# Relative-position rows with the heads innermost, and a score addition with keys outside and heads inside, in the last layer of a small language-model tower

## The diff under test

The relative rows lie with the heads innermost in `rpad`, in DRAM and in `relb`: [positions, heads] in place of [heads, positions]. Each partition's store and load is then one contiguous run (6,912 and 6,144 bytes) in place of 12 (576 and 512 bytes each), and the shift of one position is one of 12 floats. ScalarE's two copies read PSUM in the order position, group, head and write contiguously. VectorE's addition goes through keys outside and heads inside: `relb` is read contiguously, the scores in PSUM and the sums in `score` with a step of 128 floats between heads and 512 (PSUM) or 384 (`score`) between groups. `score` itself keeps its layout, and what follows is the same.

```diff
@@ ScalarE, relative_out
-                        src = ps_r_in.rearrange("p g (a j) -> p g a j", a=A)
-                        dst = rpad[b][:].rearrange("p (g a) j -> p g a j", g=G)
-                        act.activation(dst[:, :, :, 0:LPAD], src[:, :, :, 0:1].to_broadcast([128, G, A, LPAD]),
-                                       ACT.Copy)
-                        act.activation(dst[:, :, :, LPAD:LPAD + REL], src, ACT.Copy).then_inc(S["r_sb"], 1)
+                        src = ps_r_in.rearrange("p g (a j) -> p j g a", a=A)
+                        dst = rpad[b][:].rearrange("p j (g a) -> p j g a", g=G)
+                        act.activation(dst[:, 0:LPAD], src[:, 0:1].to_broadcast([128, LPAD, G, A]), ACT.Copy)
+                        act.activation(dst[:, LPAD:LPAD + REL], src, ACT.Copy).then_inc(S["r_sb"], 1)
@@ VectorE, add_relative
-                        dve.tensor_tensor(sc, psv, relb[b][:].rearrange("p (g a) k -> p g a k", g=G),
+                        heads_in = lambda x: x.rearrange("p g a k -> p k g a")
+                        dve.tensor_tensor(heads_in(sc), heads_in(psv), relb[b][:].rearrange("p k (g a) -> p k g a", g=G),
                                           ALU.add).then_inc(S["s_rd"], 1)
@@ buffers
-        rpad = two("rpad", [128, H, LPAD + REL])
-        relb = two("relb", [128, H, B])
+        rpad = two("rpad", [128, LPAD + REL, H])
+        relb = two("relb", [128, B, H])
@@ SyncE, store and load
-                        heads = rel_d[b][:, 0:HEADW * H].rearrange("t (h c) -> t h c", h=H)
-                        sp.dma_start(heads[:, :, 0:LPAD + REL], rpad[b][:]).then_inc(M_["rst"][b], 16)
+                        sp.dma_start(rel_d[b][:, 0:(LPAD + REL) * H], rpad[b][:].rearrange("p j h -> p (j h)"))\
+                            .then_inc(M_["rst"][b], 16)
...
-                        w = ROWW - 1
-                        src = rel_d[b].rearrange("t w -> (t w)")[B - 1:B - 1 + B * w].rearrange("(t w) -> t w", w=w)
-                        src = src[:, 0:HEADW * H].rearrange("t (h c) -> t h c", h=H)[:, :, 0:B]
-                        sp.dma_start(relb[b][:], src).then_inc(M_["rld"][b], 16)
+                        w = ROWW - H
+                        src = rel_d[b].rearrange("t w -> (t w)")[(B - 1) * H:(B - 1) * H + B * w]
+                        src = src.rearrange("(t w) -> t w", w=w)[:, 0:B * H]
+                        sp.dma_start(relb[b][:].rearrange("p k h -> p (k h)"), src).then_inc(M_["rld"][b], 16)
```

More of the change, by code:

```diff
@@ L1326, in behind @@
                 if 10 <= n <= 11:
-                    heads = rel_d[n - 10][:, 0:HEADW * H].rearrange("t (h c) -> t h c", h=H)
-                    sp.dma_start(heads[:, :, LPAD + REL:2 * B - 1], zrow[:].rearrange("p (h c) -> p h c", h=H))\
-                        .then_inc(rel_zero, 16)
+                    sp.dma_start(rel_d[n - 10][:, (LPAD + REL) * H:(2 * B - 1) * H], zrow[:]).then_inc(rel_zero, 16)
             pipeline(sp, ages, body, behind=behind)
@@ L1434, in tower @@
         E_ = {"posi2": sem("E_posi2")}
-        rpad = two("rpad", [128, H, LPAD + REL])
-        relb = two("relb", [128, H, B])
+        rpad = two("rpad", [128, LPAD + REL, H])
+        relb = two("relb", [128, B, H])
         def in_tiles(buf, width):
-            return buf[:].rearrange("p h s -> p (h s)")[:, 0:NT * width].rearrange("p (t n) -> p t n", n=width)
+            return buf[:].rearrange("p s h -> p (s h)")[:, 0:NT * width].rearrange("p (t n) -> p t n", n=width)
         fg, fr = in_tiles(relb[1], NODES), in_tiles(rpad[0], NODES)
@@ L1443, in tower @@
         prod = in_tiles(relb[0], LEAVES)
-        cT4 = [relb[0][:].rearrange("p h s -> p (h s)")[:, 1024 + 128 * p:1152 + 128 * p] for p in range(2)]
+        cT4 = [relb[0][:].rearrange("p s h -> p (s h)")[:, 1024 + 128 * p:1152 + 128 * p] for p in range(2)]
         fc = sb("fc", [128, NT, 32])
```

## What the kernel has to compute

```python
qkv = x @ qkv_w.T + qkv_b                      # -> q, k, v of 12 heads x 16
attn_scores = jnp.einsum('bhtd,bhsd->bhts', q, k)
rng = jnp.arange(Tx)                           # Tx = 128
rel_pos = jnp.clip(rng[None, :] - rng[:, None], -MAX_REL, MAX_REL) + MAX_REL   # MAX_REL = 16
rel_emb = rel_pos_emb[rel_pos]                 # 33 different rows
rel_scores = jnp.einsum('bhtd,tsd->bhts', q, rel_emb)
attn = jax.nn.softmax((attn_scores + rel_scores) * scale, axis=-1)
out = jnp.einsum('bhts,bhsd->bhtd', attn, v)
```

## Baseline

| | before |
|---|---|
| time, median of 3 | 1703.57 us (1697.69 to 1705.97) |
| the profiled execution | 1706.06 us, span 1704.2 us |
| PE busy | 1575.2 us (92%) |
| DVE busy | 1252.1 us (73%) |
| ACT busy | 1121.1 us (66%) |
| POOL busy | 807.2 us (47%) |
| DMA packets | 350675, 302.35 MB |
| DVE addition L729, all 64 | 112.5 us, 1757 ns each, idle before 68.7 us, of it DMA relb<-rel_d 63.6 us |
| DMA rel_d<-rpad x64 | 864 KB each |
| DMA relb<-rel_d x64 | 768 KB each, 5.2 us to landing |

### One profiled run, no edit

One profiled execution on the slowest core, in us unless ns is written; L12 is line 12 of the kernel. 1 busy time (PEld: TensorE's weight loads), 2 busy tenths in 40 slices (PEclk: granted clock), 3 DMA queues, 4 the chain that ended last, 5 costly groups with the idle time before them and its releaser, 6 DMA issues. The chain is left out here.

```text
span 1704.2 us, 58821 instructions
## 1 busy us (share of the span) xinstructions
PE 1575.2 (92%) x18950; PEld 1433.3 (84%) x18950; DVE 1252.1 (73%) x2845; ACT 1121.1 (66%) x3086; POOL 807.2 (47%) x1457
## 2 busy tenths in 40 slices
PE   4999999997479999999999999588999999999987
PEld 4888888886369999999999999477888888888873
DVE  5999999996875555555555555277899998888976
ACT  3999999995364334334333343287899999998961
POOL 5677777762022222322222322455677777766620
PEclk9999999999689999999999999689999999999987
DMA  3422222222117888888889888377788888888844
GB/s 93 104 72 71 72 73 70 73 67 54 54 56 217 259 258 257 254 259 257 254 258 256 258 255 224 97 195 200 205 226 227 223 223 223 224 217 218 224 121 148
DMA packets 350675, 302.35 MB, mean 177 GB/s; under 512 B 44669, under 2 KB 315730, under 8 KB 350610
## 3 DMA queue, kind: packets, MB, share of 16 engines
q1 hardware_dynamic: 333346, 263.01, 54.9%
q0 software_dynamic: 16032, 37.51, 8.9%
q10 hardware_dynamic: 1232, 1.00, 0.2%
HBM read 208.27 MB, written 93.15 MB: 177 GB/s over the span
## 5 line engine op out<-in xcount | busy, mean ns | idle before, releaser
L1094 ACT ACTIVATE prob<-ps_s,b1s 128x256 f32<-128x256 f32 x426 | 179.1, 472 | 345.3 <-PE ps_s L1061 307.0
L989 POOL DMA_INDIRECT xs<-zn_d,idx x71 | 68.9, 970 | 366.2 <-PE ps_t L1025 364.6
L1061 PE MATMUL ps_s<-xhi,w1hi_c 128*128 128x256 f32 x852 | 236.8, 296 | 1.6 <-ACT xhi L1087 1.6
L1061 PE MATMUL ps_s<-xhi,w1lo_c 128*128 128x256 f32 x852 | 227.1, 284 | 0.0
L1036 PE MATMUL ps_v<-probT,prob 128*128 128x192 f32 x852 | 208.3, 326 | 0.0
L1036 PE MATMUL ps_k<-probT,prob 128*128 128x192 f32 x852 | 208.1, 326 | 0.0
L417 PE MATMUL ps_q<-xT,wqk_c 128*128 128x128 f32 x1536 | 203.7, 285 | 3.4 <-ACT xT L661 2.9
L417 PEld LDWEIGHTS ps_q<-xT,wqk_c 128*128 128x128 f32 x1536 | 194.3, 200 | 7.4 <-ACT xT L661 3.6
L640 ACT ACTIVATE kT<-ps_q,halves 128x128 f32<-128x128 f32 (+1 forms) x512 | 172.3, 364 | 3.3
L1061 PEld LDWEIGHTS ps_s<-xhi,w1hi_c 128*128 128x128 f32 x852 | 164.2, 193 | 2.0 <-ACT xhi L1087 2.0
L589 ACT ACTIVATE prob<-score 128x768 f32<-128x768 f32 (+1 forms) x128 | 149.0, 1164 | 23.6 <-DVE score L744 21.8
(11 more groups left out here) (233 smaller groups left out, 4146.2 us busy)
## 6 DMA issues: line engine op xcount, KB each, us to landing
rel_d<-rpad SPq DMA_DIRECT2D x64, 864.0 KB
relb<-rel_d SPq DMA_DIRECT2D x64, 768.0 KB, 5.2
probT<-w2h SPq DMA_DIRECT2D x71, 576.0 KB, 4.2
score<-w1h SPq DMA_DIRECT2D x71, 384.0 KB, 3.3
score<-w1h SPq DMA_DIRECT2D x142, 192.0 KB, 4.4
ys_d<-ys SPq DMA_DIRECT2D x71, 192.0 KB, 5.0
tok<-b2h SPq DMA_DIRECT2D x71, 96.0 KB, 5.0
posb<-base_d SPq DMA_DIRECT2D x128, 48.0 KB
```

The lines of the kernel that those rows point to most:

```text
L1061: last = pe.matmul(dst, w, x, start=(k == 0), stop=(k == len(terms) - 1))
L1094: last = act.activation(hT[b][:, c, :], ps_s[:, j, (c % 2) * BLK:(c % 2) * BLK + BLK], ACT.Gelu, bias=b1s[b][:, c:c + 1])
```

## Measured

The edit hardly moved the run time (-0.38%).

| | before | changed |
|---|---|---|
| time, median | 1703.20 us (1697.69 to 1705.97, 4 runs) | 1694.55 us (1693.09 to 1698.33, 4 runs) |
| ratio | | 0.9962, 95% interval 0.9944 to 0.9981 |
| span of the profiled execution | 1704.2 us | 1696.5 us |
| DVE busy | 1252.1 us (73%) | 1311.0 us (77%) |
| DMA packets | 350675 | 167635 |

A forecast was written before the change was run, and what follows sets the result against it. The prediction took the second layer's steady stage as the bound, paced by the relative rows' DRAM trip, with VectorE becoming the bound after the change. +28 us less about 8 us gave +20 us: 1724 us, range 1678 to 1765 us.

The forecast's parts named there:

- a period longer by 0.45 us: Second layer's steady stage: 0.3 us a tile over today's period, 0.45 us with waiting left; +28 us over some 62 tiles.
- 8 us given back by shorter trips at both ends of the layer: Both ends of the second layer: shorter DRAM trips give back about 8 us; the last two additions alone wait 3.2 us.
- 8.6 us a tile for VectorE: Steady stage: with the longer addition VectorE needs 8.6 us a tile and becomes the bound.
- the addition's wait for the load: Steady stage: each addition's 0.8 us wait should go; alone worth at most some 0.5 us a tile.
- The addition was forecast at 2.85 us: VectorE's addition with single-element operands far apart: 2.85 us, 1.1 us more than the contiguous 1758 ns.
- 1.75 ns an element: Rate for the scattered addition, from the decoding's single-element operands: 16 to 48 elements cost 244 - 188 = 56 ns.
- The trip became shorter: Relative rows' store and load through DRAM: one long piece per partition should shorten the trip.
- ScalarE's strided copies: ScalarE's two copies out of PSUM (1277 and 516 ns) become strided and may add to the +20 us.
- The other outcome that was named: Scattered operands cost nothing, DMA wait goes, period about 7.8 us, near 1675 us; faster by over 0.5% had chance 0.27.

## Afterwards

### Why the prediction was wrong

**The main cause of the outcome.** The change has two effects of opposite sign, and the gain is the larger. The rows' new way alone (new layout, contiguous addition) took 1666.5 us against 1699.7 us: -33 us. What gains there is the rows' shorter trip through DRAM: from the issue of a store to that of its load 6.3 us became 3.7 us in the steady stage, and the load then landed in 4.3 us in place of 5.2 us. The scattered addition alone, with the rows in their old layout, took 1719.9 us: +20 us. What loses there is writing the sums to SBUF one float at a time, which makes each addition 1.1 us longer. Both together measured 1694.55 us against 1703.2 us, -8.7 us. The sum of the two single effects would be -13 us; the 4 us between them are little more than what two medians of the kernel before differ by (1703.2 and 1699.7 us), so they show no interplay.

**The step that failed** is the sum of two terms: a period longer by 0.45 us in each of some 62 tiles, +28 us, and 8 us given back by shorter trips at both ends of the layer. Both terms were wrong, and by similar amounts.

The period: in the 26 intervals in the middle of the layer the kernel before took 8.25 us a tile and the changed one 8.44 us. That is 0.19 us, not 0.45 us, and 12 us over the 63 intervals, not 28 us. The forecast had 8.6 us a tile for VectorE and raised it to 8.75 us for waits left over. VectorE had none, it was busy 200.00 of 200 us, and one tile of its work was 8.44 us. Of the 0.16 us between 8.6 and 8.44, some 0.04 us is a busy time taken per addition in the stretch (180.81 us over 24 is 7.5 us) and not per period (0.904 of 8.25 us is 7.46 us); the rest was not traced.

The ends: the steady difference was set against the whole layer, but the kernel before is slow in far more of it than its last tiles. In its first 11 intervals it took 9.68 us each, where the relative rows' store takes up to 9.6 us to land instead of some 6.3 us; the changed kernel took 8.72 us there, its stores at most 6.0 us. In the last 26 intervals the kernel before had again slowed, to 8.50 us, with most stores at 6 to 7.2 us, against 8.36 us. Measured from the steady difference, the first stretch gave back 12.7 us and the last 8.5 us, 21 us and not 8 us. The slow start was visible ahead: VectorE was busy 82.7 of the first 110 us and 194.0 of the next 212 us.

One of the two corrections would not have been enough. With the right period and the 8 us the sum is still +4 us; with the 28 us and the right ends (and 1.3 us for the stretches before the first and behind the last start) it is +8 us. Only both together give the measured sign.

**What held.** VectorE became the bound as said, and the addition's wait for the load went, 19.2 us in 24 tiles of the steady stage to none. The addition was forecast at 2.85 us and measured 2.85 us, but that was luck in part. The forecast used 1.75 ns an element, from small instructions of 16 and of 48 elements whose operands lie far apart. The group of 48 elements (244 ns) mixes two shapes, which lie apart in time. Groups of instructions of VectorE, kernel before, 1665 to 1667 us and 1681.5 to 1683.5 us:

```profile
L1537 DVE TENSOR_TENSOR fc<-rpad,relb 128x48 f32<-128x48 f32 x2 | 0.5, 271 | 0.0
```

```profile
L1537 DVE TENSOR_TENSOR fc<-rpad,relb 128x48 f32<-128x48 f32 x2 | 0.3, 216 | 0.0
...
L1537 DVE TENSOR_TENSOR fc<-rpad,relb 128x16 f32<-128x16 f32 x2 | 0.3, 188 | 0.0
```

The first takes one element from each of 48 tiles, the second three from each of 16, and the one of 16 elements one from each of 16. Like with like, 271 - 188 = 83 ns for 32 elements is 2.6 ns an element, by which the addition would have taken some 4.1 us. The measured addition is at 2854/1536 = 1.86 ns an element with its fixed part, against 1.14 ns when contiguous. The Trainium skill, "SBUF — State Buffer", section "Specifications (TRN2)", says that full bandwidth wants at least two hits in a 16-byte line and that each crossing to a new line is paid. The traces agree for writes: with only the sums scattered, each float in another line, the addition took 2.88 us against 1.75 us. No run scattered the reads of SBUF.

The trip became shorter as said: store to load fell from some 6.3 to 3.7 us at the same bytes, and the share of time that the DMA engines are busy fell from 0.85 to 0.62 at 221 to 224 GB/s. How much of this is the pieces as such is not separated: with the old rows and the scattered addition, stores of the same 1536 pieces took 4.8 us in the steady stage, where they overlap less with the load of the tile before.

**The pace before the change** was set by a loop over two tiles, in which an addition, the relative product, ScalarE's copies, the store and the load follow one another: 16.3 us from an addition to the one two tiles later, 11.2 us of it in the two transfers. A shorter transfer shortens that loop and a longer addition lengthens it, until an engine is full: VectorE at 8.44 us with the scattered addition, TensorE at 7.95 us with the contiguous one.

**ScalarE's strided copies** were named as a risk. They took 1283 and 495 ns against 1277 and 516 ns, in sum no longer than before. The other outcome that was named, a scattered addition at no cost and a period of 7.8 us, did not come: only the reading of PSUM is free, and with that alone the kernel took 1668.3 us at 7.93 us a tile.

**What stays open.** Why stores of 12 pieces a partition take up to 9.6 us in the first dozen tiles and 6.3 us later was not traced to a cause. It is not the addition's: with the old rows and the scattered addition the start was as slow, 9.52 us a tile and stores up to 8.8 us. Part of the slow start is TensorE's clock: after TensorE of the kernel before had stood idle for 3.58 us from 1181.00 us on, ahead of the relative product, its granted clock was 0.50 (1.2 GHz) from 1187 to 1191 us, and the 24 score matmuls of a tile took 1.59 us instead of 0.88 us. Over the first 110 us the granted clock was 0.88, against 0.95 with the change. How much of the 10.5 us between the two kernels' first 11 intervals that makes was not separated.

### What to carry to other kernels

A rate read from one steady stretch holds for that stretch. Where a loop goes through memory, compare busy shares or the starts of one instruction over the whole stage before a saving is called an end effect: here 11 of 63 intervals gained 10.5 us, twice what the steady 26 took back. A time per element needs rows of one shape: one mean over two shapes gave 1.75 ns where like with like gave 2.6 ns. In a re-layout, let the strided side be the PSUM read and keep SBUF writes contiguous: the scattered write was all of the cost of 1.1 us for 1536 floats. If the sums could be written in memory order at no other price, the run with only PSUM scattered shows where the kernel would stand: 1668.3 us, with TensorE busy 200.00 of 200 us. What the softmax would pay to read its scores in that order from SBUF was not measured.

### What the runs showed of the hardware

VectorE's float32 addition of 128 x 1536 takes 1.75 us whether PSUM is read contiguously or one float at a time with steps of 512 bytes and of 2048 bytes. Writing SBUF one float at a time, with steps of 512 bytes, makes it 2.83 to 2.88 us. A store of 864 KB in 128 pieces took 3.7 us from its issue to that of the load behind it; in 1536 pieces of 576 bytes it took 4.8 to 6.3 us in the steady stage and up to 9.6 us at the start of the layer. TensorE showed 97% busy in the changed kernel, at 8.44 us a tile; with the addition contiguous the period still fell by 0.5 us to 7.95 us, where it showed 100%.
